# Moving the expert products' operands to one place modulo 128 bytes in a fused attention and mixture-of-experts kernel

## The chip, the cores and the metric

The kernel runs on one core of a Trainium2 chip. The metric is device time in microseconds (us) of one execution, lower is better. The engines are TensorE (PE for its matmuls, PEld for its weight loads), VectorE (DVE), ScalarE (ACT), GpSimd (POOL) and SyncE (SP), which issues most DMAs.

## The reference

The inputs are `x` (4 batches of 256 tokens, 256 wide) and a context (4 x 256 x 64). Each batch first adds a 256 x 256 matrix of learned similarities, and then a mixture of 8 experts, all of them computed for all tokens:

```python
x = x + _L0_xattn_ref(ctx_512, _layernorm(x, axis=-1), Wq, Wk, gamma_raw)
# inside: sim = q k^T, keep the 76 largest of each row, sigmoid, symmetrise, mix with layernorm(x)
x = x + _L0_ffn_ref(_layernorm(x, axis=-1), gate_w, fc1_w, fc1_b, fc2_w, fc2_b, alpha)
# inside:
h = jnp.einsum('th,ehi->eti', x, fc1_w) + fc1_b[:, None, :]
h = jax.nn.gelu(h, approximate=False)
y = jnp.einsum('eti,eih->eth', h, fc2_w) + fc2_b[:, None, :]
out = jnp.einsum('eth,te->th', y, combine)      # combine: softmax of the 2 best of 8 gates
```

## The kernel before, in words

Everything stays in SBUF. A float32 product is made of three products in the type float32r: an operand `v` is split into `v_hi` (its rounding to float32r) and `v_lo` (the rest), and `hi*hi + hi*lo + lo*hi` is accumulated in PSUM. So there are six operands of the expert products: the normalised and transposed tokens `xt_hi`, `xt_lo`, the weights `w_hi`, `w_lo` of both layers, and the hidden activations `h_hi`, `h_lo`.

The program of each engine is written out by hand with semaphores. The main loop has 32 steps `s` (4 batches of 8 experts). In step `s`, `up(s)` (line 472) makes the hidden values of expert `s` in 12 matmuls: the stationary operand is a 128 x 128 block of `w_hi` or `w_lo`, the moving one is `xt_hi` or `xt_lo`, 128 x 256. Two steps later (`LAG = 2`) `down(s)` (line 494) makes that expert's output, again in 12 matmuls: stationary is a block of `h_hi` or `h_lo`, moving is `w_hi` or `w_lo`. TensorE thus runs up(s), down(s-2), up(s+1), down(s-1) and so on. Between them stand, at fixed experts of each batch, four gate products (line 427, stationary `gate_parts`, 16 columns, moving `xt_hi`, `xt_lo`), transposes (lines 403, 415, 435), bias sums (line 446) and a sum of flags (line 373). A few products of ones (line 378, bf16, stationary and moving operand in the same tile `warm`) fill the start.

ScalarE applies gelu (line 595) and rounds (`h_hi`, line 603), GpSimd makes `h_lo` (line 719), and VectorE adds each expert's output to the accumulator (line 1122); VectorE also does the next batch's top-k search in between. The plain weights are loaded to `w_sb` only for experts 0, 1 and 2 (`POOL_HI = (0, 1, 2)`); experts 3 to 7 are loaded by casting DMAs straight to `w_hi`, and `w_lo` of experts 2 to 7 is made by an accumulating DMA onto `-w_hi`. No instruction touches `w_sb[:, 3]` to `w_sb[:, 7]`.

SBUF tensors lie one behind the other in the order of their `sb(...)` lines, and no other line names an address. The places that matter come from these lines, in bytes per partition: `attn_sb` 4608, `x_sb` 8192, `small_sb` 780, `w_sb` 32768, three `b2` tensors of 1024, `gate_parts` 128, `w_hi` and `w_lo` 32768 each; then the tensors of the search, and among them

```python
missed = sb("missed", [P, 2 * TILES], BF16)
sb("spacer", [P, 16])
any_missed = sb("any_missed", [1, BATCHES])
```

where `spacer` is used by nothing; `left`, `top`, `half`, `x1`, `xn`, `xt_hi`, `xt_lo` come behind it, then `spacer_behind` (96 bytes, unused), the small tensors of the gate, and `h_act`, `h_hi`, `h_lo`, `acc`.

Of the kernel before, what the change touches and what calls it, by code (L numbers as in the profile page):

```python
# [13 lines left out]
P = 128  # L14
# [15 lines left out]
POOL_HI = (0, 1, 2)  # L30
# [29 lines left out]
def xattn_moe_program(nc, x, attn, small, w, b2, out):  # L60

    HID = x.shape[2]
    D = attn.shape[0]
    TOKENS = attn.shape[1] - 2 * D
    EXPERTS = w.shape[1]
# [3 lines left out]
    CH = HID // P  # L70
# [12 lines left out]
    with ExitStack() as ctx:  # L83
        def sb(name, shape, dt=F32):
            return ctx.enter_context(nc.sbuf_tensor(name, shape, dt))
# [18 lines left out]
            cut[n] for n in ("gamma", "alpha", "identity", "expert", "above", "split"))  # L104
        gate_sb = cut["gate_w"].rearrange("p (c e) -> p c e", c=CH)
        b1_sb = cut["b1"].rearrange("p (e c) -> p e c", c=CH)
        w_sb = sb("w_sb", [P, EXPERTS, 2, CH, HID])

        PARTS = 3
        b2_sb = sb("b2_sb", [PARTS * EXPERTS, HID])  # L110
# [24 lines left out]
        above = sb("above", [P, TILES, N])  # L135
        count = sb("count", [P, TILES])
        missed = sb("missed", [P, 2 * TILES], BF16)
        sb("spacer", [P, 16])
        any_missed = sb("any_missed", [1, BATCHES])
        left = sb("left", [P, TILES, N])  # L140
        top = sb("top", [P, TILES, WINDOW])
# [1133 lines left out]
```

## Time and profile before

| what | before |
|---|---|
| median of 3 runs (lowest to highest) | 124.1 us (124.0 to 124.27) |
| the profiled execution | 124.19 us |
| its span, first to last instruction | 122.4 us |
| PE busy, share of the span | 115.7 us, 95% |
| DVE busy | 95.1 us, 78% |
| ACT busy | 83.5 us, 68% |
| POOL busy | 73.7 us, 60% |
| granted TensorE clock, mean | 1.000 |

The span leaves out what lies before the first and behind the last instruction: 124.19 - 122.4 = 1.8 us. Matmuls overlap in their pipeline, so that one of them is shown as lasting 276 to 285 ns while the next starts some 115 ns behind it; the pace is read from the starts, or from the chain of work that ended last, which gives each run of 12 matmuls of one line with its length on that chain.

### The profile page before, as it was taken

What the parts mean: (1) busy time and instruction counts of PE and PEld (TensorE: products, weight loads), DVE (VectorE), ACT (ScalarE), POOL (GpSimd) and SP (SyncE); (2) the same over time, 40 slices, a digit from 0 to 9 for tenths busy, and PEclk for the clock granted to TensorE, in tenths of its full rate; (3) what the DMA queues carried; (4) which work ended last, traced back from release to release, by engine and by line L of the source; (5) the groups of instructions that cost most, each with busy time, mean ns of one, the idle gap of its engine ahead of it and who ended that gap; (6) DMA issues with size and microseconds to landing.
All of it is one profiled execution on the core that took longest, in us unless ns stands there. A gap on an engine that the chain in (4) does not pass through costs nothing.

```text
span 122.4 us, 2780 instructions
## 1 busy us (share of the span) xinstructions
PE 115.7 (95%) x890; PEld 107.6 (88%) x890; DVE 95.1 (78%) x412; ACT 83.5 (68%) x208; POOL 73.7 (60%) x91
## 2 busy tenths in 40 slices
PE   6995999899999999999999999999999999999990
PEld 3542665799999999999999999999999999999990
DVE  0088898989999999999998899999957229722581
ACT  4288898799998895499857954995546455556500
POOL 3089999759899735656694356466943444844400
PEclk9999999999999999999999999999999999999999
DMA  1999969999994000020000000200000002000002
GB/s 54 211 348 415 360 157 218 222 284 161 186 209 84 11 5 0 0 94 3 0 0 0 5 3 0 86 3 5 0 0 0 5 0 86 3 0 5 0 0 86
DMA packets 3488, 10.12 MB, mean 83 GB/s; under 512 B 432, under 2 KB 976, under 8 KB 3472
## 3 DMA queue, kind: packets, MB, share of 16 engines
q0 software_dynamic: 1584, 5.77, 20.7%
q1 hardware_dynamic: 1888, 4.16, 10.3%
q8 instruction: 7, 0.11, 0.4%
q14 instruction: 9, 0.07, 0.2%
HBM read 8.81 MB, written 1.05 MB: 81 GB/s over the span
## 4 chain that ended last, share of the span: by engine, by line
PE 82%; DVE 9%; POOL 3%; issue 2%; ACT 2%; DVEq 0%
PE p_h L472 37%; PE p_y L494 35%; PE p_y L378 2%; DVE acc L1122 2%; PE p_g L427 2%; DVE top L941 1%; PE p_a L403 1%; POOL w_lo L698 1%; PE p_s L363 1%; PE p_x L415 1%; ACT act_waste L563 1%; POOL rstd L683 1%; PE p_s L446 1%; DVE above L901 1%; PE p_g L435 1%
## 5 line engine op out<-in xcount | busy, mean ns | idle before, releaser
L719 POOL TENSOR_TENSOR h_lo<-h_act,h_hi 128x512 fp32r<-128x512 f32 x31 | 40.2, 1300 | 28.6 <-ACT h_hi L603 25.2
L595 ACT ACTIVATE h_act<-p_h,small_sb 128x256 f32<-128x256 f32 x64 | 26.7, 469 | 21.3 <-PE p_h L472 21.0
L472 PE MATMUL p_h<-xt_hi,w_hi 128*128 128x256 f32 x128 | 32.8, 280 | 0.1
L472 PE MATMUL p_h<-xt_hi,w_lo 128*128 128x256 f32 x128 | 32.6, 278 | 0.0
L1122 DVE SCALAR_TENSOR_TENSOR acc<-p_y,comb,acc 128x256 f32<-128x256 f32 x55 | 23.9, 475 | 11.2 <-PE p_y L494 10.5
L494 PE MATMUL p_y<-w_hi,h_hi 128*128 128x256 f32 x126 | 25.7, 285 | 0.0
L472 PE MATMUL p_h<-xt_lo,w_hi 128*128 128x256 f32 x128 | 25.1, 278 | 0.0
L494 PE MATMUL p_y<-w_hi,h_lo 128*128 128x256 f32 x126 | 24.9, 280 | 0.0
L494 PE MATMUL p_y<-w_lo,h_hi 128*128 128x256 f32 x126 | 24.9, 279 | 0.0
L472 PEld LDWEIGHTS p_h<-xt_hi,w_hi 128*128 128x128 f32 x128 | 24.1, 188 | 0.4 <-issue 0.4
L472 PEld LDWEIGHTS p_h<-xt_hi,w_lo 128*128 128x128 f32 x128 | 24.1, 188 | 0.0
L603 ACT ACTIVATE h_hi<-h_act 128x512 fp32r<-128x512 f32 x32 | 20.2, 630 | 0.9
L472 PEld LDWEIGHTS p_h<-xt_lo,w_hi 128*128 128x128 f32 x128 | 19.4, 188 | 0.0
L494 PEld LDWEIGHTS p_y<-w_lo,h_hi 128*128 128x128 f32 x126 | 19.3, 189 | 0.0
L494 PEld LDWEIGHTS p_y<-w_hi,h_hi 128*128 128x128 f32 x126 | 19.1, 189 | 0.1
L494 PEld LDWEIGHTS p_y<-w_hi,h_lo 128*128 128x128 f32 x126 | 19.2, 188 | 0.0
L378 PE MATMUL p_y<-warm 128*128 128x256 bf16 x26 | 5.7, 401 | 1.2 <-DVE warm L1134 1.2
L798 DVE BATCH_NORM_STATS2 stats<-x_sb 128x6 f32<-128x256 f32 x8 | 3.0, 416 | 4.8 <-DMA x_sb<-x 4.8
L683 POOL TENSOR_TENSOR rstd<-veps,neg_half 128x2 f32<-128x2 f32 x8 | 6.6, 822 | 0.2 <-DVE veps L810 0.2
L690 POOL DMA_DIRECT2D w_hi<-w x5 | 3.7, 735 | 4.7 <-DMA x_sb<-x 4.7
L580 ACT ACTIVATE w_lo<-w_hi 128x1024 fp32r<-128x1024 f32 x6 | 6.2, 1046 | 0.3 <-POOL w_hi L687 0.3
L941 DVE MAX8 top<-left 128x8 f32<-128x256 f32 x16 | 5.9, 409 | 0.4 <-DVE left L946 0.4
(148 smaller groups left out, 192.2 us busy)
## 6 DMA issues: line engine op xcount, KB each, us to landing
w_lo<-w POOLq DMA_DIRECT2D x6, 512.0 KB, 5.9
w_hi<-w POOLq DMA_DIRECT2D x5, 512.0 KB, 7.5
w_sb<-w SPq DMA_DIRECT2D x3, 512.0 KB, 6.1
x_sb<-x SPq DMA_DIRECT2D x1, 768.0 KB, 9.1
out<-acc SPq DMA_DIRECT2D x3, 256.0 KB, 2.5
x_sb<-x SPq DMA_DIRECT2D x1, 256.0 KB, 4.6
out<-acc SPq DMA_DIRECT2D x2, 128.0 KB, 2.0
attn_sb<-attn SPq DMA_DIRECT2D x1, 192.0 KB, 4.7
```

The source lines that it names most:

```text
L378: nc.tensor.matmul(p_y[1][:, 0:N], warm[:, 0:P], warm[:], start=True, stop=True)
L472: last = nc.tensor.matmul(tiled(p_h[s % 2])[:, c, :], w_[:, e, 0, k, c * P:(c + 1) * P], v[:, b % 2, k, :], start=n == 0, stop=n == len(pr ...
L494: last = nc.tensor.matmul(dst, v[:, s % (LAG + 1), k, t * P:(t + 1) * P], w_[:, e, 1, k, :], start=n == 0, stop=n == len(trio) - 1)
L580: nc.scalar.activation(w_lo[:, e], w_hi[:, e], ACT.Copy, scale=-1.0).then_inc(w_neg_ready, 1)
L595: last = nc.scalar.activation(h_act[:, s % 2, c], tiled(p_h[s % 2])[:, c, :], ACT.Gelu, bias=b1_sb[:, e, c:c + 1])
L603: nc.scalar.activation(h_hi[:, s % (LAG + 1)], h_act[:, s % 2], ACT.Copy).then_inc(h_hi_ready, 1)
L683: nc.gpsimd.tensor_tensor(rs[:, b, :], veps[:, b, :], neg_half[:], ALU.pow).then_inc(ready, 1)
L690: nc.gpsimd.dma_start(w_hi[:, e], w[:, e].bitcast(F32R)).then_inc(w_hi_in[CAST_IN.index(e)], 16)
L719: nc.gpsimd.tensor_tensor(h_lo[:, s % (LAG + 1)], h_act[:, s % 2], h_hi[:, s % (LAG + 1)], ALU.subtract).then_inc(h_lo_ready, 1)
L798: nc.vector.bn_stats(stats[:, t, :], x_sb[:, b, t]).then_inc(ln1_stats, 1)
L941: step_of_tile(nc.vector.max(top[:, t, 8 * r:8 * r + 8], left[:, t]))
L1122: last = nc.vector.scalar_tensor_tensor(acc[:, b % 2, t], tiled(y_bank(s, t))[:, t, :], comb[:, b, t, e:e + 1], so_far, ALU.mult, ALU.add)
```

## The change

Two allocations change their size. `w_sb` holds three experts in place of eight, so all that lies behind it moves down by 5 x 4096 = 20480 bytes, a multiple of 128. `spacer` grows from 64 to 128 bytes, so all behind it moves up by 64 bytes. No instruction is added, removed or moved, and no shape changes.

```diff
-        w_sb = sb("w_sb", [P, EXPERTS, 2, CH, HID])
+        w_sb = sb("w_sb", [P, len(POOL_HI), 2, CH, HID])
...
-        sb("spacer", [P, 16])
+        sb("spacer", [P, 32])
```

## Rows read from the trace of the kernel before

**Rows 1.** Page of the profile: the engines' busy time, and 40 slices of the span.
```profile
PE 115.7 (95%) x890; PEld 107.6 (88%) x890; DVE 95.1 (78%) x412; ACT 83.5 (68%) x208; POOL 73.7 (60%) x91
...
PE   6995999899999999999999999999999999999990
...
PEclk9999999999999999999999999999999999999999
```

**Rows 2.** All that TensorE waited for in the run (us in total, times, longest).
```profile
PE p_h L363 <- ACT u_sb L534: 1.3, 1, 1.3
PE p_y L378 <- DVE warm L1134: 1.2, 1, 1.2
PE p_x L415 <- DVE xn L1026: 0.6, 1, 0.6
PE p_a L356 <- ACT m_sb L621: 0.3, 1, 0.3
```

**Rows 3.** The chain that ended last (start us, length us, what), from its products.
```profile
22.45 0.33 PE p_y L378 x3
...
99.35 1.37 PE p_h L472 x12
100.72 0.22 PE p_g L435 x2
100.94 1.38 PE p_y L494 x12
102.31 1.36 PE p_h L472 x12
103.67 1.42 PE p_y L494 x12
105.09 1.41 PE p_h L472 x12
106.51 1.38 PE p_y L494 x12
107.88 1.36 PE p_h L472 x12
109.24 1.42 PE p_y L494 x12
```

**Rows 4.** Line 494 alone, from 107.0 to 107.6 us (durations ns min/median/max).
```profile
L494 PE MATMUL p_y<-w_lo,h_hi x2: 276/276/276, 107.3 to 107.4; 128*128 128x256 f32 x2
```

**Rows 5.** Line 494 alone, from 109.6 to 110.5 us.
```profile
L494 PE MATMUL p_y<-w_lo,h_hi x3: 281/281/281, 109.4 to 110.1; 128*128 128x256 f32 x3
L494 PEld LDWEIGHTS p_y<-w_lo,h_hi x2: 187/190/192, 109.9 to 110.0; 128*128 128x128 f32 x2
```

**Rows 6.** TensorE in order of time around a gate (start us, length us of the merged group).
```profile
70.00 0.40 PE L472 MATMUL p_h<-xt_lo,w_hi 128*128 128x256 f32 x2
70.23 0.39 PE L427 MATMUL p_g<-xt_hi,gate_parts 128*16 128x256 f32 x2
70.46 0.39 PE L427 MATMUL p_g<-xt_lo,gate_parts 128*16 128x256 f32 x2
70.69 0.40 PE L494 MATMUL p_y<-w_hi,h_hi 128*128 128x256 f32 x2
```

**Rows 7.** The same around the first gate.
```profile
24.62 0.40 PE L427 MATMUL p_g<-xt_lo,gate_parts 128*16 128x256 f32 x2
```

**Rows 8.** Busy time by stretch: PE, PEld, DVE, ACT, POOL, granted clock, DMA share, GB/s.
```profile
22.90:46.40 23.50, 23.50 (x202) 23.28 (x203) 22.11 (x100) 21.94 (x55) 18.78 (x21) 1.00 0.67 137
46.40:70.70 24.30, 24.30 (x212) 24.20 (x211) 23.00 (x101) 18.24 (x46) 14.33 (x16) 1.00 0.04 13
95.00:114.60 19.60, 19.60 (x172) 19.60 (x171) 9.43 (x38) 10.56 (x24) 10.00 (x13) 1.00 0.04 15
```

**Rows 9.** Groups of instructions on VectorE and GpSimd (busy us, mean ns, idle before).
```profile
L802 DVE BATCH_NORM_STATS2 stats<-x 128x6 f32<-128x256 f32 x8 | 3.0, 417 | 0.0
L798 DVE BATCH_NORM_STATS2 stats<-x_sb 128x6 f32<-128x256 f32 x8 | 3.0, 416 | 4.8 <-DMA x_sb<-x 4.8
...
L719 POOL TENSOR_TENSOR h_lo<-h_act,h_hi 128x512 fp32r<-128x512 f32 x31 | 40.2, 1300 | 28.6 <-ACT h_hi L603 25.2 <-PE p_y L494 2.6 <-DVE xn L1026 0.8
L698 POOL TENSOR_TENSOR w_lo<-w_sb,w_hi 128x512 fp32r<-128x512 f32 x4 | 5.4, 1351 | 0.4 <-DVE x_sb L1004 0.3
```

## The prediction

> **What bounds the kernel now.** I read the page first: TensorE is busy 95% of the span, in every slice from the ninth to the last but one, at a granted clock of 1.0, which is the 2.4 GHz level [rows 1]. Then its waits: there are only four, 3.4 us together, and all stand on lines that run before the expert products [rows 2]. So from 22.9 us on, TensorE waits for nothing that the profile shows, and the time is the number of matmuls times their pace. What is left to win or lose is the pace itself, and the chain shows that it isn't constant. Twelve equal matmuls take 1.36 to 1.38 us in some blocks and 1.41 or 1.42 us in others, with no idle time between [rows 3]: 1.36 / 12 = 113 ns and 1.415 / 12 = 118 ns from one start to the next. I call them short and long blocks, and the two paces 113 and 118. Over the whole chain I count 21 blocks of lines 472 and 494 up to 1.39 us, 37 between 1.41 and 1.44 us, four others (the first block, and three that begin behind a transpose or a small sum and take 1.47 or 1.48 us), and two long blocks that the chain leaves for VectorE at the end: 64 in all, 39 of them long. Both lines occur at both paces.
>
> The same instruction shows it too. A matmul of `h_hi` with `w_lo` lasts 276 ns in a short block [rows 4] and 281 ns in a long one [rows 5], and there some weight loads last 192 ns beside others of 187. The extra 5 ns a matmul is all of the difference in pace (118 - 113), and nothing in the shapes, the clock or the waits differs. Something stalls the two streams that TensorE reads at the same time, the moving operand of one matmul and the weights of the next.
>
> One more thing is to be seen in the order of the blocks. The pace holds through a block and over the change from down to up (1.38 then 1.36; 1.42 then 1.41), and it switches where up is followed by down (1.36 then 1.42; 1.41 then 1.38) [rows 3]. Inside a block the loaded weights and the moving operand stand 64 bytes apart modulo 128, in up (32 against 96) as in down (96 against 32). For a matmul or two at each border they stand at the same place: `h` and `xt` both at 96 from up to down, `w` and `w` both at 32 from down to up.
>
> **The change part by part.** *The smaller `w_sb`* moves what lies behind it by 20480 bytes, 0 modulo 128. Its dropped part is touched by nothing, so no instruction and no DMA goes. I cost it at nothing; what covers it is that both streams of every product move by the same amount.
>
> *The 64 bytes for VectorE, ScalarE and GpSimd.* The tiles that move are read and written by the same instructions. VectorE's statistics take 417 ns from `x1` at 96 and 416 from `x_sb` at 0 [rows 9], so a place modulo 128 is worth 1 ns there. GpSimd's subtraction takes 1300 ns with all three tiles at 96 and 1351 with `w_sb`, `w_hi`, `w_lo` at 32 [rows 9]. If those 51 ns came of the place, 31 instructions of line 719 would take 1.6 us more, under 28.6 us of idle time ahead of them; were that cover gone, the 1.6 us would show. I take nothing for either, from both sides.
>
> *The 64 bytes for TensorE* are the change. All 768 expert matmuls now load weights at 32 while they stream at 32: the distance is 0 in both loops and at both borders. What that does has to be taken from the few pairs at distance 0. The best is the gate, whose two weight blocks are 64 bytes each, at 32 and 96, and whose moving operand is at 96. The second matmul of each pair has its weights loaded at distance 0. A pair of matmuls at pace 118 spans 0.40 us and a pair at pace 113 spans 0.39, and each of the two gate pairs spans 0.39 between neighbours of 0.40 on both sides [rows 6]. From the first to the second pair is 0.23 us, of which 0.39 - 0.28 = 0.11 lies between the two of a pair, so 0.12 follows for the matmul whose weights come at distance 64. That speaks for distance 0 giving pace 113. Against it: in the first gate the second pair spans 0.40 [rows 7], with the DMA engines busy then [rows 8], and 16 columns of weights are not 128.
>
> So the sum. If every block goes at pace 113, 39 x (1.415 - 1.365) = 1.95 us are won. If all go at pace 118, 24 blocks (the 21 and the three) lose 0.05 us each, 1.2 us. These two are the bounds that the rows of this kernel give. I take the first of the two, by the gate, but not its whole size, because of what is late next. VectorE is busy 22.1 of 23.5 us and 23.0 of 24.3 us in the first two batches, 94 and 95% [rows 8], and a down block waits for the sum of two blocks before. There, up to 70.7 us, 20 of the 39 long blocks lie, and I let half of their gain stay with VectorE's queue: 20 x 0.05 / 2 = 0.5 us. In the other 19, from 70.7 us on, VectorE has room (in the last batch 9.4 of 19.6 us) and the gain counts in full: 19 x 0.05 = 0.95 us. Together 1.45 us. The profiled execution took 124.19 us, 0.1 over the median shown, so 124.19 - 1.45 = **122.7 us**, with its own range from 122.2 (all of the 1.95) to 123.7 (a third of the 1.45, if the small products between the blocks still put some of them at pace 118).
>
> **The rivals.** *Nothing changes.* The pace may depend on when a weight load starts against the matmul beside it, and not on addresses. For it: both paces exist at one and the same distance of 64, and lines 472 and 494 have both. The switch at up to down would then come of something else there, as the two semaphores that `down` waits on ahead of its first matmul. Against it: `up` has a wait too, and nothing switches there; nor does anything at the wait in the middle of `down`. The mix stays, and the time is 124.2 us. The Trainium skill, page SBUF — State Buffer, section "Who interferes with whom", speaks for this rival: it gives PE two independent read ports, one for the moving operand and one for weights, and says that "PE and ACT never wait on anyone". By that rule the sum would be 0 and not 1.45 us; the 276 and 281 ns of one instruction show that the trace doesn't agree with it fully, whatever makes the 5 ns.
>
> *Slower: distance 0 locks pace 118.* The two streams then run through the same places modulo 128, and what now happens in 39 blocks happens in all. It decides if a load of 128 columns meets the stream at distance 0 where one of 16 escapes it; the first gate is its evidence. Its price is the 1.2 us above: 125.4 us. If a load is hit twice where it is now hit once, each block takes 1.36 + 2 x 0.05 = 1.46 us or a little more: 39 x 0.05 + 24 x 0.10 = 4.4 us, 128.5 us. Nothing in the trace shows such a block, so this has a small chance.
>
> *Faster than any block now.* The three products of ones, with both operands in one tile and so at distance 0, go at 0.33 / 3 = 110 ns [rows 3]. If that were the pace of all, 768 x (113.5 - 110) = 2.7 us come on top of the 1.95: 119.5 us. They are bf16, half the bytes, and VectorE would bind long before.
>
> **How the numbers follow.** Mostly short blocks: 0.45. A pace under 113: 0.04. Nothing: 0.18. All blocks long: 0.23. Longer than any now: 0.10. A measurement of this kernel can tell about 0.2%, 0.25 us, from no change. So faster 0.49, same 0.18, slower 0.33. The range runs from 121.8 (a little under the whole 1.95) to 126.0 (all blocks long, and the 0.5 us that GpSimd's tiles could add if a third of the 1.6 showed); it leaves out the two extreme cases, 0.14.
>
> **What would show it.** After the change the chain's blocks of 12 should be at 1.36 to 1.38 us for the most part, the border from up to down should no longer switch the pace, and one matmul should last 276 to 279 ns. VectorE's idle time should shrink in the first two batches, and TensorE may show its first waits there. If the count of long blocks is near 39 again, the address plays no part. If the mean block is over 1.42 us, distance 0 is the bad one, and the sum has the wrong sign.

## The result and the profile after

The changed kernel takes 126.02 us (median of 4 runs, 125.95 to 126.28) against 124.05 us for the kernel before on the same chip: a ratio of 1.0148, 95% interval 1.0126 to 1.017. It is slower by 1.5%; 122.7 us was forecast. Of all executions below, one of e8_all_at_112 (129.41 us) was in a slow state, and its ratio leaves that one out.

| what | before | after |
|---|---|---|
| median | 124.05 us | 126.02 us |
| the profiled execution, its span | 124.19, 122.4 us | 126.28, 124.5 us |
| PE busy | 115.7 us | 117.7 us |
| DVE, ACT, POOL busy | 95.1, 83.5, 73.7 us | 95.4, 83.3, 73.6 us |
| blocks of 12 on the chain up to 1.39 us | 21 | 0 |
| blocks from 1.41 to 1.44 us | 37 | 57 |
| all longer ones | 4 | 5 |

The page of the profile after, engines and slices as in [rows 1]: only TensorE's two busy times have grown by more than 0.3 us, and the clock is where it was.

```profile
PE 117.7 (95%) x890; PEld 109.4 (88%) x890; DVE 95.4 (77%) x412; ACT 83.3 (67%) x208; POOL 73.6 (59%) x91
...
PE   6987998999999999999999999999999999999990
...
PEclk9999999999999999999999999999999999999999
```

What TensorE waited for after the change (us in total, times, longest; one more wait, of 0.6 us, is on line 351). As in [rows 2] every wait is on a line ahead of the expert products.

```profile
PE p_y L378 <- DVE warm L1134: 1.2, 1, 1.2
PE p_h L363 <- ACT u_sb L534: 0.8, 1, 0.8
PE p_x L415 <- DVE xn L1026: 0.7, 1, 0.7
...
PE p_a L356 <- ACT m_sb L621: 0.3, 1, 0.3
```

The chain after (start us, length us, what), over the same stretch of the program as [rows 3]. There the blocks went 1.37, 1.38, 1.36, 1.42, 1.41, 1.38, 1.36, 1.42; here all are 1.42.

```profile
101.00 1.42 PE p_h L472 x12
102.42 0.22 PE p_g L435 x2
102.64 1.42 PE p_y L494 x12
104.05 1.42 PE p_h L472 x12
105.47 1.42 PE p_y L494 x12
106.90 1.42 PE p_h L472 x12
108.32 1.42 PE p_y L494 x12
109.75 1.42 PE p_h L472 x12
111.17 1.42 PE p_y L494 x12
```

The first block of expert products starts at 23.01 us where it started at 22.90, so the prologue gave 0.1 us of the 2.1 us of span. The 62 blocks of 12 on the chain add up to 87.3 us before and 89.1 us after, 1.8 us more; the rest, some 0.2 us, lies in the small products between them and in the rounding of the lengths. Of the 1.8 us, 21 short blocks that became long give 21 x 0.055 = 1.15 us (from a mean of 1.370 to 1.425), the 37 long ones gave 37 x 0.007 = 0.26 us more, three that follow a transpose or a sum went from 1.47 and 1.48 to 1.54 us (0.19 us), and one block of the profiled execution stands at 1.61 us, with some 0.19 us of it in two long steps between products at 35.4 us. This execution is 0.26 us above the median of its kernel, about that last term.

Matmuls of line 494 after the change, 112.0 to 112.5 us (durations min/median/max in ns): the one that lasted 276 ns in [rows 4] and 281 in [rows 5] lasts 279 to 282.

```profile
L494 PE MATMUL p_y<-w_lo,h_hi x2: 279/280/282, 112.0 to 112.1; 128*128 128x256 f32 x2
```

And the other engines, as in [rows 9] (busy us, mean ns, idle before). VectorE's statistics take 414 ns from either place. GpSimd's subtraction, whose tiles are all at 32 now, takes 1295 ns and not the 1351 of the weights' one: those 51 ns didn't come of the place.

```profile
L802 DVE BATCH_NORM_STATS2 stats<-x 128x6 f32<-128x256 f32 x8 | 3.0, 414 | 0.0
L798 DVE BATCH_NORM_STATS2 stats<-x_sb 128x6 f32<-128x256 f32 x8 | 3.0, 414 | 4.9 <-DMA x_sb<-x 4.9
...
L719 POOL TENSOR_TENSOR h_lo<-h_act,h_hi 128x512 fp32r<-128x512 f32 x31 | 40.1, 1295 | 30.9 <-ACT h_hi L603 27.2 <-PE p_y L494 2.8 <-DVE xn L1026 0.9
L698 POOL TENSOR_TENSOR w_lo<-w_sb,w_hi 128x512 fp32r<-128x512 f32 x4 | 5.4, 1351 | 0.4 <-DVE x_sb L1004 0.3
```

### The profile page after: what moved, and what is told of

Same layout as the page of the kernel before. It is cut to its first block, busy times and chain, and to the rows that moved or that the text cites. A ratio compares the mean times of both kernels' runs of the same rounds, so it can differ in the third digit from the quotient of the medians.

```text
span 124.5 us, 2780 instructions
## 1 busy us (share of the span) xinstructions
PE 117.7 (95%) x890; PEld 109.4 (88%) x890; DVE 95.4 (77%) x412; ACT 83.3 (67%) x208; POOL 73.6 (59%) x91
## 4 chain that ended last, share of the span: by engine, by line
PE 78%; DVE 10%; DMA 4%; POOL 3%; issue 2%; ACT 1%; SPq 0%; DVEq 0%
PE p_h L472 37%; PE p_y L494 35%; DMA x_sb<-x 4%; DVE acc L1122 2%; PE p_g L427 2%; DVE top L941 1%; PE p_a L403 1%; POOL w_lo L698 1%; PE p_x L415 1%; POOL rstd L683 1%; PE p_s L446 1%; ACT act_waste L563 1%; DVE above L901 1%; PE p_g L435 1%; PE p_a L415 1%
## 5 line engine op out<-in xcount | busy, mean ns | idle before, releaser
L719 POOL TENSOR_TENSOR h_lo<-h_act,h_hi 128x512 fp32r<-128x512 f32 x31 | 40.1, 1295 | 30.9 <-ACT h_hi L603 27.2
L472 PE MATMUL p_h<-xt_hi,w_hi 128*128 128x256 f32 x128 | 33.4, 283 | 0.1
L1122 DVE SCALAR_TENSOR_TENSOR acc<-p_y,comb,acc 128x256 f32<-128x256 f32 x55 | 23.9, 474 | 12.1 <-PE p_y L494 11.6
L472 PE MATMUL p_h<-xt_hi,w_lo 128*128 128x256 f32 x128 | 33.1, 281 | 0.0
```

The costliest lines, as they stand in the source:

```text
L472: last = nc.tensor.matmul(tiled(p_h[s % 2])[:, c, :], w_[:, e, 0, k, c * P:(c + 1) * P], v[:, b % 2, k, :], start=n == 0, stop=n == len(pr ...
L719: nc.gpsimd.tensor_tensor(h_lo[:, s % (LAG + 1)], h_act[:, s % 2], h_hi[:, s % (LAG + 1)], ALU.subtract).then_inc(h_lo_ready, 1)
L1122: last = nc.vector.scalar_tensor_tensor(acc[:, b % 2, t], tiled(y_bank(s, t))[:, t, :], comb[:, b, t, e:e + 1], so_far, ALU.mult, ALU.add)
```

## The experiments

"Distance" is the place of the streamed operand less that of the loaded weights, modulo 128 bytes.

### One edit alone: e1_spacer and e2_w_sb

```diff
# e1_spacer
-        sb("spacer", [P, 16])
+        sb("spacer", [P, 32])
# e2_w_sb
-        w_sb = sb("w_sb", [P, EXPERTS, 2, CH, HID])
+        w_sb = sb("w_sb", [P, len(POOL_HI), 2, CH, HID])
```

Each run has its one hunk alone, against the kernel before.

> Only the spacer of 128 bytes; w_sb keeps eight experts. Theory 1 (the distance modulo 128 between the loaded and the streamed operand sets the pace): the whole loss is here, ratio 1.013 to 1.017 to the kernel before, all blocks of 12 at 1.42 to 1.43 us and none at 1.36. Rival (the 20480 bytes by which everything behind w_sb moves set it): ratio within 0.998 to 1.002, some 21 blocks at 1.36 to 1.39 us as before.

> Only w_sb of three experts; the spacer stays at 64 bytes. Theory 1: ratio within 0.998 to 1.002, blocks of 1.36 and of 1.41 us as before. Rival (the 20480 bytes): ratio 1.013 to 1.017. If both edits matter, each of the two runs shows a part.

The spacer alone gives 125.99 us, a ratio of 1.0177 (1.0108 to 1.0247), with no block under 1.42 us. The interval is wide because one of its four executions took 127.55 us; the medians, 125.99 against 124.07 us, give 1.0155. The smaller `w_sb` alone gives 124.15 us, 0.9985 (0.9959 to 1.0012), with 24 blocks up to 1.39 us. So the loss comes with the 64 bytes, and the smaller `w_sb` has no part in it that these runs show.

### The other place for everything: e12_swapped

```diff
+        sb("spacer_ahead", [P, 16])
         w_hi = sb("w_hi", [P, EXPERTS, 2, CH, HID], F32R)
```

> The kernel before with 64 unused bytes ahead of w_hi, so that all behind it moves by 64: the weights lie at 96 and xt, h, x1, half, acc at 32, as these do in the changed kernel, but the distance to the weights is 64 again. Theory 1 and 3 (the distance between load and stream decides, not the place of either): ratio to the kernel before within 0.997 to 1.003, and the blocks of 1.36 and of 1.41 us stand in the same order as before. Rival (the place 32 of xt, h and the tiles of the other engines is what costs): ratio 1.013 to 1.018, no blocks of 1.36 us.

It takes 123.77 us against 124.06: 0.9975 (0.9962 to 0.9988). On its chain 31 blocks are up to 1.39 us, and none is up to that length in the changed kernel. In its last batch (lines are numbered one higher there):

```profile
103.45 1.42 PE p_y L495 x12
104.87 1.41 PE p_h L473 x12
106.28 1.38 PE p_y L495 x12
107.66 1.36 PE p_h L473 x12
```

So `xt`, `h` and the tiles of the other engines may lie at 32 without loss, as long as the weights stand 64 bytes from them. What counts is the distance, not the place. The order of the blocks in its last batch is that of the kernel before; over the whole chain the count of short ones is higher by ten, and what makes them so isn't shown. It is also the one version here that is faster than both kernels, by 0.25% over the kernel before.

### One loop at distance 0, the other at 64: e3_xt_alone

```diff
# against the changed kernel
-        sb("spacer_behind", [P, 24])
+        sb("spacer_behind", [P, 40])
```

> The changed kernel, with the second spacer 64 bytes larger: xt_hi and xt_lo stay at 32, h_hi and h_lo go back to 96. Theory 1, distance by distance: up blocks (weights 32, stream 32) all at 1.42 us; down blocks (load 96, stream 32) mixed, with some at 1.36 to 1.38 us; ratio to the kernel before 1.005 to 1.015. Rival (one pace locks over all blocks, whichever distance the block has): up and down blocks are equal, and the ratio is either 1.014 or under 1.0.

125.76 us, 1.0133 (1.0101 to 1.0165). The end of its chain:

```profile
104.92 1.41 PE p_y L494 x12
106.33 1.43 PE p_h L472 x12
107.76 1.41 PE p_y L494 x12
109.17 1.42 PE p_h L472 x12
110.59 1.41 PE p_y L494 x12
```

Over the whole chain, but for the first block and three behind a sum of flags, the up blocks (distance 0) take 1.42 to 1.44 us, 1.429 on the mean, and the down blocks (64) 1.41 or 1.42, 1.412 on the mean. That small difference is all of the theory that held. The ratio doesn't tell the two apart, since the rival's 1.014 lies in its interval, and the short down blocks that the theory expected are not there: none is under 1.41 us. Distance 64 allows the short block, as the kernel before shows; it doesn't give it.

### Each distance by itself: e4_series and e5_entries

```diff
# e4_series: at the end of TensorE's program, 16 times with other places a, b
+            for i in range(24):
+                nc.tensor.matmul(p_x[:, 0:N], load(i, a), move(i, b), start=True, stop=True)
```

`load` and `move` cut 128 and 256 columns from `w_hi`, shifted by `a` and `b` bytes; the result is used by nothing. The runs with products appended (e4, e5, e9, e10, e11) are one execution each.

> The kernel before with 16 series of 24 products appended to TensorE's program, whose result is used by nothing. Weights and stream are cut from w_hi, so only their places modulo 128 differ between the series: in order the load and the stream lie (bytes behind 32) at 0/64, 0/0, 0/64, 0/32, 0/96, 0/16, 0/48, 0/80, 0/112, 64/0, 64/64, 0/64, 0/0, 0/64, 0/256, 0/8. Theory 1: each distance has a pace of its own with TensorE alone at work; distance 0 (series 2, 11, 13, 15) takes 118 to 119 ns a product, so 2.85 us for 24, and distance 64 (series 1, 3, 10, 12, 14) 113 or 118, so 2.72 or 2.83 us; some other distance may be under 113. Rival (the other engines' traffic in SBUF makes the stalls): all series go at one pace, 113 ns or less. Rival (only the start of a load against its neighbour counts): series of the same distance differ among themselves as much as series of different distances.

The series on the chain of e4_series, from the second on in the order of the expectation (start us, length of 24 products):

```profile
122.01 2.88 PE p_x L537 x24
124.90 2.83 PE p_x L539 x24
127.72 2.80 PE p_x L541 x24
130.52 2.88 PE p_x L543 x24
133.40 2.73 PE p_x L545 x24
...
141.83 2.72 PE p_x L551 x24
...
147.38 2.87 PE p_x L555 x24
150.26 2.72 PE p_x L557 x24
152.98 2.88 PE p_x L559 x24
```

Distance 0 takes 2.87 or 2.88 us, 120 ns a product, wherever it comes (lines 537, 555, 559). Distance 64 takes 2.83 us four times (118 ns) and 2.72 us once (113 ns, line 557): the same products, the same places, two paces, and other products ahead of them. So a part of two of the expected readings holds: distance 0 has one pace, as theory 1 said, and series of distance 64 differ among themselves, as the last rival said. At 64 something else than the distance says which pace is taken. VectorE, ScalarE and GpSimd have nothing left to do from the second series on, so their traffic doesn't make the stalls. Distances 16 and 112 (lines 545, 551) took 114 and 113 ns here, 32 (541) 117, 48 (547) 118, 80 and 96 (549, 543) 120. So an equal place is not the only slow one: 80 and 96 bytes are as slow in this series.

In e5_entries the eight distances come three times in series of 16, behind three different entries.

```diff
+            enter_at_0()          # four products at distance 0; later enter_turning(), enter_at_16()
+            for i in range(16):
+                nc.tensor.matmul(p_x[:, 0:N], load(i, 0), move(i, 64), start=True, stop=True)
```

> The kernel before with series of 16 products appended, whose result is used by nothing, loaded at 32 and streamed 0, 16, 32 to 112 bytes behind it; the eight distances three times over: behind four products at distance 0, behind four transposes, behind four products at distance 16. Then four series with weights of 16 columns, at distances 0, 64, 0, 64. Theory 2 (each distance has one or two steady paces, and where it has two the products just before choose): distance 0 takes 120 ns after every entry, distance 64 takes 113 after some and 118 after others, 48, 80, 96 stay at 118 to 120, and 16 and 112 are open: either 113 after all three, or 118 after one. Rival (the distance alone sets the pace): the three series of one distance agree within 1 ns, 64 too. For the 16 columns: if my reading of the gate was good in itself, distance 0 takes 113 and 64 takes 116; if it was not, both take the same, or 0 takes more.

Distance 0 took 119 to 120 ns after all three entries, and distance 96 took 120. Distance 64 took 118 after all three, so this run didn't show its second pace. Neither 16 nor 112 held 113 (the series take 1.88 to 1.91 and 1.86 to 1.88 us, 116 to 119 ns on the mean). The last four series, with weights of 16 columns at distances 0, 64, 0, 64:

```profile
175.80 1.82 PE p_x L619 x16
177.62 1.83 PE p_x L621 x16
...
181.29 1.83 PE p_x L625 x16
```

1.83 / 16 = 114 ns at either distance. These narrow loads don't tell the two distances apart, and the gate, on which the forecast leaned, loads 16 columns.

### The border between the blocks: e9_borders and e6_all_at_64

```diff
# e9_borders: nine stretches, each with its own places
+            for r in range(4):
+                for i in range(12):      # up: distance 64
+                    nc.tensor.matmul(p_x[:, 0:N], load(i, 0), move(i, 64), start=True, stop=True)
+                for i in range(12):      # down: distance 64 as well, from another place
+                    nc.tensor.matmul(p_a[:, 0:N], load(i, 64), move(i, 0), start=True, stop=True)
```

> The kernel before with 9 stretches of 96 products appended, whose result is used by nothing; each stretch has four times 12 products of an up kind and 12 of a down kind, with no waits between. In the first eight every block has distance 64 inside; only the border distances differ: from up to down 0, 112, 96, 80, 64, 48, 32, 16 and from down to up 0, 16, 32, 48, 64, 80, 96, 112. The ninth has distance 0 everywhere. Theory 3 (distance 64 has two steady paces, and what stands at the border tips it from one to the other): the first stretch alternates as the kernel before does, blocks of 1.36 and 1.41 us two by two; the fifth, without any other distance, keeps one length; the ninth has every block at 1.42 to 1.44 us. Some stretch among the others may stay at 1.36 us. Rival (the waits of the real program, or other engines, switch the pace): with no waits no stretch alternates, and all eight have one length.

Blocks of 12 on its chain: the first stretch (lines 536, 538: border distance 0, as in the kernel before), two blocks of the fifth (556, 558: 64 everywhere) and two of the ninth (576, 578: 0 everywhere).

```profile
119.10 1.41 PE p_x L536 x12
120.51 1.38 PE p_a L538 x12
121.89 1.36 PE p_x L536 x12
123.25 1.42 PE p_a L538 x12
124.66 1.41 PE p_x L536 x12
126.08 1.38 PE p_a L538 x12
127.45 1.36 PE p_x L536 x12
128.81 1.42 PE p_a L538 x12
...
172.44 1.41 PE p_x L556 x12
173.85 1.41 PE p_a L558 x12
...
213.25 1.44 PE p_a L578 x12
214.68 1.44 PE p_x L576 x12
```

The first stretch repeats the kernel before to 0.01 us a block: long, short, short, long. There is no wait in it, and from its third block on no other engine is at work and no transfer to speak of. All eight blocks of the fifth take 1.41 or 1.42, all of the ninth 1.44. The first eight stretches differ only in the places of the second kind of block, and with them in both borders. So these places make the switch, and neither the semaphores of `down` nor the others' traffic is needed for it. A border at distance 0 is not needed either: of eight blocks each, the first stretch has four up to 1.39 us, but so has the second (borders 112 and 16), and the eighth (16 and 112) has five. No stretch kept the short block throughout.

e6_all_at_64 puts the fifth stretch into the changed kernel: the rows of the weights are padded, and `xt_hi` and `xt_lo` start 64 bytes later in larger tensors (left out below), so that everything loaded as weights is at 32 and everything streamed at 96.

```diff
+        def weights(name):
+            rows = sb(name, [P, EXPERTS, 1056], F32R)
+            return rows[:, :, 0:2 * 528].rearrange("p e (j m) -> p e j m", j=2)[
+                :, :, :, 0:CH * HID].rearrange("p e j (c n) -> p e j c n", c=CH)
+        w_hi = weights("w_hi")
+        w_lo = weights("w_lo")
```

> The changed kernel with padded rows, so that all that is loaded as weights (the first layer's w_hi and w_lo, and h_hi, h_lo) lies at 32 and all that streams (xt_hi, xt_lo, and the second layer's w_hi and w_lo) at 96: the distance is 64 in the blocks and at both borders. Theory 2: no border has distance 0 any more, so the pace no longer switches there; nearly all blocks take one of the two lengths, 1.36 us (ratio to the kernel before 0.984) or 1.415 us (ratio 1.01), and the products between the blocks choose which. Rival (something else than the distance at the border switches the pace): blocks of both lengths as before, ratio 0.997 to 1.003.

126.59 us, 1.016 (1.0077 to 1.0242). On its chain 54 blocks take 1.40 to 1.43 us and four are shorter: the pace does not switch, and it is the long one that stays. The ratio is above the 1.01 expected since this layout also loses time ahead of the loop. In the profiled execution TensorE waits 2.5 us for the first normalised tokens (0.6 in [rows 2]), and its granted clock, of the two levels 1.2 and 2.4 GHz, is 0.65 of the higher one on the mean of the first block (1.00 before). That block starts at 24.59 us instead of 22.90 us and takes 2.19 us instead of 1.65:

```profile
PE p_x L425 <- DVE xn L1036: 2.5, 1, 2.5
...
PEclk9999999689999999999999999999999999999999
...
24.59 2.19 PE p_h L482 x12
```

The other 61 blocks on the chain show the pace by itself. They take 85.6 us before, 87.4 after the change and 86.1 here. So with distance 64 everywhere these blocks lose 0.5 us, and with distance 0 everywhere 1.8 us. The even distance 64 by itself wins nothing; the short blocks of the kernel before are owed to its uneven places.

### The distances 16 and 112 in the kernel: e7_all_at_16 and e8_all_at_112

The edit is that of e6 with 516 and 540 in place of 528, rows of 1088 for the latter, and `xt` shifted by 16 and 112 bytes.

> The same with the streamed operands 16 bytes behind the loaded ones, modulo 128. Theory 2: if 16 holds 113 ns as in its one series, nearly all blocks take 1.36 us and the ratio to the kernel before is 0.982 to 0.987. Rival: places off a 32-byte step cost the other engines more than this gives, or the blocks mix; ratio over 0.995.

> The same at 112 bytes. Theory 2: as for 16, blocks of 1.36 us and a ratio of 0.982 to 0.987; if only one of 16 and 112 holds, the other mixes. Rival: ratio over 0.995, with the blocks of both lengths.

1.023 (1.0159 to 1.0301) and 1.0159 (1.0052 to 1.0266): misses. The cost ahead of the loop is of the same kind (the first block takes 2.90 us in both), and the other 61 blocks take 86.5 and 86.4 us. Nearly all blocks lie between 1.39 and 1.42 us, so what one series of e4 each showed at 113 or 114 ns doesn't hold in the loop.

### Tipping the pace on purpose: e10_tip and e11_tip_by_load

```diff
# six stretches at distance 64 in the blocks and at the borders; ahead of some of them
+            tip(1)            # e10: one product at 0/0;  e11: at 64/64, or 64/0
```

> The kernel before with six stretches of 96 products appended (four times 12 and 12, result used by nothing), all of them at distance 64 inside and at the borders. They differ in what stands ahead: nothing, one product at distance 0, four transposes, four transposes and one product at distance 0, four transposes and two such products, one product at distance 0. Theory 3 (two steady paces, a single product at distance 0 can tip one into the other, and at distance 64 alone the pace then keeps): the first stretch has eight blocks of 1.41 us; behind a tip all eight blocks of a stretch have one length after a few products, 1.36 us in some. Rival (113 ns is no steady pace of its own but the tail of the border's disturbance, which dies out): every stretch is back at 1.41 us by its second or third block.

> Again six stretches of 96 products (result used by nothing), weights at 32 and stream 64 bytes behind, in the blocks and at the borders; but what stands ahead of them is now one product with its weights 64 bytes further (load and stream at 64/64), nothing, one product at 64/0, one at 64/64, four transposes and one at 64/64, two at 64/64. Theory 3, narrowed (the pace is tipped where the place of the load jumps by 64 while the stream stays, as from up to down in the kernel before, and the pace of distance 64 then keeps): the first or the sixth stretch has all its eight blocks at 1.36 to 1.37 us after the first products, the second stretch goes on as the first ended, and a later tip puts it back to 1.41. Rival (113 ns dies out by itself): no stretch has more than two blocks under 1.40 us.

No product tipped anything: in both runs nearly every block takes 1.41 us, the longest 1.42. My narrowed theory, that a jump of the load alone tips the pace, fell, and the rival of these two runs is not refuted by them, since the 113 ns never arose. What stands against the rival is line 557 of e4, which is at that pace to its 24th product, and the two blocks in a row of e9's first stretch. What stood ahead of line 557 was a row of 24 products at 64/64; one and two of them had no effect in e11, and a longer row wasn't tried. What tips the pace, and whether it would last longer than some 24 products, is open.

## Why the prediction was wrong

**What bounds the kernel: right.** TensorE still waits for nothing in the loop, and nearly the whole loss is in its pace, all but the 0.1 us ahead of the first block.

**`w_sb` and the other engines at nothing: right.** e2 gives 0.9985 with an interval that holds 1, and the four means of VectorE and GpSimd above moved by 5 ns at most.

**That the border from up to down would stop switching the pace: right.** On the chain of the kernel before, a down block directly follows an up block 16 times, and 13 times the length changes there between short and long; in the changed kernel it never does. e9 shows that the operands' places do the switching, though not that it takes a border at distance 0.

**The step that failed is "That speaks for distance 0 giving pace 113", taken from the gate's pairs.** e5 shows that weights of 16 columns go at 114 ns at distance 0 and at 64, so [rows 6] told nothing of a load of 128 columns. Such a load at distance 0 takes 119 to 120 ns after every entry tried, in e4 and e5, and no block of the changed kernel is under 1.42 us. I had written that 16 columns are not 128 and that the first gate [rows 7] spoke against me, and still gave this reading the greater weight. With it the sign of the sum went over to the rival "distance 0 locks pace 118", which is what happened: all blocks are long, and their mean is over the 1.42 us that the prediction named as the sign of it.

**That rival's price was too low.** It stood at 1.2 us, from 24 blocks at the 1.415 us of the long ones. Nearly all blocks came out at 1.42 to 1.44 us, so the long blocks lost too: 1.8 us on the chain in place of 1.2, or 1.6 without the two long steps of this one execution. Distance 0 is not the long pace of distance 64 but a pace of its own: 119 to 120 ns against 118 in the series, and 87.4 against e6's 86.1 us in 61 blocks of the loop. Its sum had no row in the trace of before; it needed a series of full loads at that distance.

**The rival "nothing changes" was half a truth.** At distance 64 the addresses inside a block don't decide the pace: e4 has both paces at one place. But the distance matters: no series and no block at distance 0 goes at 113 ns. The Trainium skill, page SBUF — State Buffer, section "Who interferes with whom", gives PE two independent read ports, and the prediction took from it, for this rival, a sum of 0 and not 1.45 us. This case doesn't agree: in e4, with the other engines done, one and the same pair of streams takes 120 ns at distance 0 and 113 or 118 at 64. The 276 and 281 ns of the trace before, both at distance 64, were no evidence for or against that rule. What makes the 2 to 7 ns isn't shown by any run, and neither is that it is the two reads that meet, since no run has one of them alone.

**VectorE as the next bound** wasn't put to the test, since TensorE became slower; its wait for line 494 grew from 10.5 to 11.6 us.

## What to carry to other kernels

Where TensorE is busy without waits and equal blocks of matmuls still differ in length, compare the places of the operand that is loaded and of the one that is streamed beside it, modulo 128 bytes; here an equal place cost 1.5% of the whole kernel, and in the series 80 and 96 bytes were as slow. Don't read that cost from matmuls of another shape in the same trace: append a series of the very instruction, at each distance, to the end of the program, which takes one run. Then try the distance in the loop itself, since 16 and 112 bytes were fast in one series and not in the loop. And look at the border between two kinds of block as well as inside them, since a layout that looks more even can lose what the uneven one had.

## What the runs showed of the hardware that was not expected

- The same product at the same places runs at 113 ns in one series and at 118 in others (e4: 2.72 and 2.83 us for 24). The products ahead have a part in it: the up blocks of e9 have the same places in the first and the fifth stretch, and alternate between 1.41 and 1.36 us in the first alone.
- A shift of 8 bytes counts as distance 0 does: the last series of e4, streamed 8 bytes behind the load, took as long as those at 0, and so did the one at 256, which is 0 modulo 128.

```profile
158.69 2.88 PE p_x L563 x24
161.57 2.88 PE p_x L565 x24
```

- With weights of 16 columns a product takes 114 ns at distances 0 and 64 (e5).
